# Small ScalarE operations in place of VectorE's, and VectorE's residual add ahead of the row statistics, in a fused graph-attention and feed-forward kernel

## The chip, the cores and the metric

One Trainium2 chip; the kernel runs on one of its cores. The metric is the device time of one execution in microseconds (us). The engines are PE (TensorE, matmuls), DVE (VectorE), ACT (ScalarE), POOL (GpSimd, which also issues the indirect DMAs) and SP (plain DMAs). Each runs its own list of instructions in order and waits on semaphores that the others raise.

## The reference, cut to what matters

```
u  = layernorm(x)                                    # first norm
q, k, v = u@Wq, u@Wk, u@Wv                           # only rows with edges need them
a  = softmax over the edges of a node (k[src].q[dst]) applied to v[src]
z  = layernorm(u + a@Wo) * g1 + b1                   # second statistics
g  = x + layernorm(z + relu(z@W1 + b1)@W2 + b2)      # x1 in the kernel
n  = layernorm(g)                                    # third norm
n_q  = clip(round(n*127/max|n|))                     # per row, integers
h  = relu((n_q @ wup_q) * scale)                     # 512 -> 32, "inner layer"
h3 = clamp(round(h));  h3_q = requantised per row
out = g + (h3_q @ wdown_q) * scale                   # 32 -> 512
```

x has 10,000 rows of 512. There are 2,500 edges.

## The kernel before

**Units.** The rows are handled in units of 256 rows (two tiles of 128 partitions by 512): 30 units of rows without edges, then 10 units with one row for each edge ("edge units"). All units pass through the same pipeline, one step for each unit: in step t the engines work on units t to t-4 at once. `run(n, stage)` in `step` runs a stage for unit t-n. No scheduler is at work: the order on each engine is the order in which the code is written.

**What a unit passes through.** n=0: rows arrive, statistics (`stage_A` or `stage_A_edge`, L313 or L339 and L343; `aggregate`, L320 to L328), reciprocal deviation on POOL (`rows_scale`, L787 and L789), `normalise` on ACT (L617), transpose on PE (L980), `evict_uT` on ACT (L647). n=1: `hidden` on PE (L998), `relu` on ACT (L660, L661), `hidden_low` on DVE (L432), `rows_back` and `ffn` on PE (L1018, L1024), statistics (L349, L356) and `stage_D` on DVE (L363). n=2: `stage_E` (L373) makes g, here called x1, and its row sums; `x1_mean` (L379) makes minus the mean; `square_x1` on ACT (L639) the centred squares and their sums; `stage_F1` (L384) the largest square of each row. n=1 and 2: `powers` on DVE (L390 to L394) gathers six numbers for each row and POOL raises them to -1/2 (L801); `quant_scale` on POOL (L809 to L814) makes from them the scale K and the bias Kb with which `quantise` on ACT (L625) writes integers. n=3: `transpose_xq` and `up` on PE (L955, L965) with `evict_xqT` on ACT between them (L632), then `stage_G` in six parts on DVE (L406 to L419), transpose on PE (L988), `evict_q2T` on ACT (L653), `down` on PE (L1007). n=4: `stage_H` on DVE (L426) adds the result to x1 and POOL scatters the rows (L835).

**The edges' attention** is woven into the steps of the first 30 units, one tenth of it for every three steps. I call these three steps c0, c1 and c2. c0 holds DVE's statistics of gathered rows (L470) and the scores; c1 ACT's copies of the transposed rows (`edge_hT`, L692), for which PE's first projection (L1075) waits; c2 the broadcasts (L1106) with DVE's multiplies and scans (L512, L516). POOL's `edge_scale` (L866 to L871) ends in c0, and ACT's L687 waits for it. Step 30 is the first with an edge unit; its output projection is PE's L1115.

**Where the code fixes the order.** In a step DVE runs A, (H), aggregate, (H), E, `hidden_low`, mean, G1 to G6, statistics, F1, powers, D. PE's `down` waits for D, since both use the banks FB. `stage_H` waits for `down`.

Of the kernel before, what the change touches and what calls it, by code (L numbers as in the profile page):

```python
# [32 lines left out]
def gnn_ffn_kernel(nc, x, src, dst, Wq, Wk, Wv, Wo, ln1_g, ln1_b, ln2_g, ln2_b, W1, b1, W2, b2, w_up, w_down, out):  # L33
# [39 lines left out]
    with es:  # L73
# [11 lines left out]
        neghalf, wsu127 = sb([P, 6]), sb([P, 1])  # L85
# [28 lines left out]
        amx, ascl = sb([P, 2]), sb([P, 2])  # L114
        K, Kb, rs1 = two([P, 2]), two([P, 2]), two([P, 2])
# [33 lines left out]
        amx_s, F_c, K_s, rs1_s = sem("amx_s"), sem("F_c"), sem("K_s"), sem("rs1_s")  # L149
# [91 lines left out]
        def _(dve):  # L241
# [134 lines left out]
            def x1_mean(q, par):  # L376
                u = num(q, par)
                dve.wait_ge(x1_s, 2 * u + 2)
                V.tensor_scalar(m3neg[par][:], xsum[par][:], -1.0 / D, None, ALU.mult).then_inc(m3neg_s, 1)  # L379

# [5 lines left out]
            def powers(q, par, live):  # L386
                t = num(q, par)
                if live(1):
                    dve.wait_ge(S_mv, 2 * t)
                    last = V.tensor_scalar(pw[par][:, 0:2], mv2[1 - par][:, :, 1], EPS, None, ALU.add)  # L390
                if live(2):
                    V.tensor_scalar(pw[par][:, 2:4], ss3[par][:], 1.0 / D, EPS, ALU.mult, ALU.add).then_inc(pw_c, 1)
                    dve.wait_ge(pw_c, t - 1)
                    last = V.scalar_tensor_tensor(pw[par][:, 4:6], pw[par][:, 2:4], EPS * EPS, amx[:], ALU.mult, ALU.max)  # L394
                if live(1) or live(2):
                    last.then_inc(pw_s, 1)

            def stage_G(q, par, n):
                u = num(q, par)
                if n == 1:  # L400
                    dve.wait_ge(up_s, u + 1)
                    dve.wait_ge(rs1_s, u + 1)
                else:
                    dve.wait_ge(G_c, 5 * u + n - 1)
                if n == 1:
                    V.scalar_tensor_tensor(h1[:], SMQ[:, 0:2 * FF].rearrange("p (j f) -> p j f", j=2), 0.0,  # L406
                                           bc_last(rs1[par], FF), ALU.max, ALU.mult).then_inc(G_c, 1)
                elif n == 2:
                    V.tensor_scalar(h3[:], h1[:], wsu127[:, 0:1], 127.0, ALU.mult, ALU.min).then_inc(G_c, 1)
                elif n == 3:  # L410
                    V.tensor_reduce(hmx[:], h3[:], AX.X, ALU.max).then_inc(G_c, 1)
                elif n == 4:
                    V.tensor_scalar(hmc[:], hmx[:], EPS, None, ALU.max).then_inc(G_c, 1)
                elif n == 5:
                    V.tensor_scalar(rs2[par][:], hmc[:], wsd127[:], None, ALU.mult)
                    V.reciprocal(hinv[:], hmc[:]).then_inc(G_c, 1)
                else:
                    at_least(dve, q2_pe, u)
                    V.scalar_tensor_tensor(q2[:], bc_last(hinv, FF), 127.0, h3[:], ALU.mult, ALU.mult).then_inc(q2_s, 1)  # L419
# [15 lines left out]
            def step(q, par, k=None, gaps={}):  # L435
# [4 lines left out]
                if k is None:  # L440
                    run(0, stage_A)
                    gap("stats")
                    run(4, stage_H)
                    run(0, aggregate, k)
                else:
                    run(0, stage_A_edge, k)
                    run(0, aggregate, k)
                    run(4, stage_H)
# [3 lines left out]
                run(2, x1_mean)  # L452
                gap("E")
                for n in range(1, 6):
                    run(3, stage_G, n)
# [98 lines left out]
            def weights_b():  # L554
# [5 lines left out]
                V.tensor_scalar(wsu127[:], ws[:, 0:1], 1.0 / 127.0, None, ALU.mult)  # L560
# [48 lines left out]
        def _(act):  # L609
# [10 lines left out]
            def quantise(q, par):  # L620
                u = num(q, par)
                act.wait_ge(K_s, u + 1)
                at_least(act, xq_pe, u)
                for j in range(2):
                    A.activation(qi[:, j, :], x1[par][:, j, :], ACT.Identity, bias=Kb[par][:, j:j + 1],  # L625
                                 scale=K[par][:, j:j + 1]).then_inc(qm_s, 1)
# [36 lines left out]
            def step(q, par, edge=False, gaps={}):  # L663
# [7 lines left out]
                run(0, normalise, edge)  # L671
                gap("xn")
# [79 lines left out]
        def _(pool):  # L752
# [50 lines left out]
            def quant_scale(u):  # L803
# [379 lines left out]
```

## Time and profile before

| | us |
|---|---|
| median of 3 runs | 740.77 (740.58 to 742.41) |
| the profiled execution, its own time | 745.05 |
| its span, first to last instruction | 743.3 |
| busy: PE, DVE, ACT, POOL | 603.0, 606.7, 435.3, 532.0 |
| mean granted TensorE clock | 0.918 of full |

PE and DVE are each busy for about four fifths of the span; the first 92 us are loading, sorting of edges and the filling of the pipeline. A busy share says only how full an engine is, and not which of them is waited for: in the rows below, [1.26 <-ACT sb L632] behind a row is the idle time ahead of it, and the line of the engine that ended it.

### The profile page before, as it was taken

To read this page: it belongs to the slowest core of one execution; us is meant where nothing else is said; L and a number is where in the kernel's file an instruction comes from. 1 tells how busy PE (TensorE), PEld (TensorE's weight loads), DVE (VectorE), ACT (ScalarE), POOL (GpSimd) and SP (SyncE) were. 2 spreads that over 40 slices of the span, in tenths; PEclk is the share of its full clock that TensorE was granted. 3 is DMA by queue.
4 is the path that set the end of the run, shared out by engine and by line. 5 is a ranking of instruction groups with operands and counts; after the bars stand their busy time and mean duration, and the time that the engine had idled before them with its cause. 6 is when DMAs were issued, how large, how long until landed. Compare 5 with 4: busy or idle time off the path is not lost.

```text
span 743.3 us, 11800 instructions
## 1 busy us (share of the span) xinstructions
PE 603.0 (81%) x3218; PEld 433.5 (58%) x3218; DVE 606.7 (82%) x1615; ACT 435.3 (59%) x803; POOL 532.0 (72%) x664
## 2 busy tenths in 40 slices
PE   0094999999989988989999889889469999999620
PEld 0083777667666766766776667667345555555410
DVE  3404589999899899899897989997987999999861
ACT  0020658577487585585675676865556667676630
POOL 3774577888778778778787788776676777777631
PEclk9997999999899898998998999989869999999765
DMA  6602222213213223223132132223132433423111
GB/s 109 193 5 84 74 62 64 88 57 99 71 57 100 70 92 119 71 73 97 56 98 72 56 99 70 84 85 114 56 114 85 139 114 116 138 95 103 43 44 50
DMA packets 35677, 63.47 MB, mean 85 GB/s; under 512 B 15322, under 2 KB 20442, under 8 KB 35585
## 3 DMA queue, kind: packets, MB, share of 16 engines
q0 software_dynamic: 17280, 51.97, 22.2%
q1 hardware_dynamic: 18344, 10.95, 5.2%
q14 instruction: 38, 0.30, 0.2%
q8 instruction: 15, 0.25, 0.1%
HBM read 37.09 MB, written 21.06 MB: 78 GB/s over the span
## 4 chain that ended last, share of the span: by engine, by line
PE 44%; DVE 20%; issue 16%; ACT 8%; POOL 6%; DMA 3%; DVEq 1%; SPq 1%; ACTq 0%; POOLq 0%
PE bank L1075 16%; PE bank L1115 7%; PE bank L998 6%; PE bank L980 4%; PE bank L1093 3%; DVE sb L426 2%; PE bank L1018 2%; DVE sb L373 2%; ACT sb L632 2%; DVE sb L363 2%; PE bank L1106 1%; PE bank L1007 1%; ACT sb L625 1%; POOL out_dram L835 1%; DVE sb L516 1%
## 5 line engine op out<-in xcount | busy, mean ns | idle before, releaser
L1075 PE MATMUL bank<-sb 128*128 128x256 f32 x640 | 155.4, 400 | 0.7 <-ACT sb L692 0.7
L1075 PEld LDWEIGHTS bank<-sb 128*128 128x128 f32 x640 | 125.6, 201 | 20.3 <-ACT sb L692 1.1
L826 POOL DMA_INDIRECT sb<-in_x_dram,sb x80 | 88.2, 1103 | 30.8 <-issue 27.5
L835 POOL DMA_INDIRECT out_dram<-sb x80 | 83.0, 1037 | 33.4 <-issue 22.8
L625 ACT ACTIVATE sb<-sb 128x512 int16<-128x512 f32 x80 | 60.7, 805 | 69.1 <-POOL sb L812 69.1
L796 POOL TENSOR_TENSOR sb<-sb 128x1024 f32<-128x1024 f32 x40 | 94.4, 2361 | 8.9 <-DVE sb L363 8.9
L647 ACT ACTIVATE sb<-bank,sb 128x256 f32<-128x256 f32 x160 | 77.1, 562 | 21.1 <-PE bank L980 20.7
L998 PE MATMUL bank<-sb 128*96 128x256 f32 x320 | 86.3, 417 | 0.8 <-issue 0.8
L801 POOL TENSOR_TENSOR sb<-sb 128x6 f32<-128x6 f32 x41 | 57.3, 1398 | 34.1 <-DVE sb L394 33.8
L1093 PE MATMUL bank<-sb 128*128 128x256 f32 x320 | 75.7, 390 | 0.8 <-ACT sb L719 0.8
L1115 PE MATMUL bank<-sb 128*128 128x512 f32 x160 | 73.2, 600 | 0.0
L426 DVE SCALAR_TENSOR_TENSOR sb<-bank,sb 128x512 f32<-128x512 f32 x80 | 55.9, 739 | 18.8 <-PE bank L1007 17.5
L998 PEld LDWEIGHTS bank<-sb 128*96 128x96 f32 x320 | 52.8, 175 | 25.6 <-issue 10.4
L1093 PEld LDWEIGHTS bank<-sb 128*128 128x128 f32 x320 | 60.5, 194 | 11.5 <-issue 2.6
L617 ACT ACTIVATE sb<-sb 128x512 f32<-128x512 f32 x80 | 60.8, 807 | 4.5 <-POOL sb L789 3.4
L639 ACT ACTIVATE sb<-sb 128x512 f32<-128x512 f32 x80 | 56.8, 712 | 7.9 <-DVE sb L379 7.4
L373 DVE SCALAR_TENSOR_TENSOR sb<-sb 128x512 f32<-128x512 f32 x80 | 57.8, 759 | 1.9 <-issue 0.5
L687 ACT ACTIVATE sb<-sb 128x512 f32<-128x512 f32 x40 | 29.3, 803 | 46.8 <-POOL sb L871 46.8
L787 POOL TENSOR_TENSOR sb<-sb 128x2 f32<-128x2 f32 x40 | 35.8, 895 | 29.0 <-DVE sb L324 25.5
L363 DVE SCALAR_TENSOR_TENSOR sb<-bank,sb 128x512 f32<-128x512 f32 x80 | 56.2, 743 | 0.3
L859 POOL DMA_INDIRECT sb<-in_x_dram,sb x40 | 39.6, 990 | 23.3 <-issue 11.7
L698 ACT ACTIVATE sb<-bank 128x512 f32<-128x512 f32 x40 | 23.5, 587 | 51.6 <-PE bank L1075 44.8
(180 smaller groups left out, 1248.4 us busy)
## 6 DMA issues: line engine op xcount, KB each, us to landing
sb<-sb SPq DMA_DIRECT2D x10, 512.0 KB, 3.2
sb<-in_x_dram,sb POOLq DMA_INDIRECT x120, 3.6
out_dram<-sb POOLq DMA_INDIRECT x80, 3.0
sb<-in_L_gnn_Wk_dram SPq DMA_DIRECT2D x1, 1024.0 KB, 7.4
sb<-in_L_gnn_Wq_dram SPq DMA_DIRECT2D x1, 1024.0 KB, 9.7
sb<-in_L_gnn_Wv_dram SPq DMA_DIRECT2D x1, 1024.0 KB, 8.6
sb<-in_L_gnn_Wo_dram SPq DMA_DIRECT2D x1, 1024.0 KB, 6.8
sb<-in_dst_dram SPq DMA_DIRECT2D x1, 390.6 KB
```

What stands on the lines that cost most here:

```text
L363: V.scalar_tensor_tensor(sg[:, j, :], FB[j][:], mv2[par][:, j, 0:1], g2_bc[:], ALU.subtract, ALU.mult).then_inc(sg_s, 1)
L373: V.scalar_tensor_tensor(x1[par][:, j, :], sg[:, j, :], pwo[1 - par][:, j:j + 1], xb[par][:, j, :], ALU.mult, ALU.add, accum_out=xsum[par] ...
L426: V.scalar_tensor_tensor(res[par][:, j, :], FB[j][:], rs2[par][:, j:j + 1], x1[par][:, j, :], ALU.mult, ALU.add).then_inc(res_s, 1)
L625: A.activation(qi[:, j, :], x1[par][:, j, :], ACT.Identity, bias=Kb[par][:, j:j + 1], scale=K[par][:, j:j + 1]).then_inc(qm_s, 1)
L647: A.activation(uT[:, k, :], TP[k // 2][:, (k % 2) * ROWS:(k % 2 + 1) * ROWS], ACT.Identity, bias=bln1_col[:, k:k + 1], scale=g1_col[:, k:k ...
L796: G.tensor_tensor(xb[par][:], xin[par][:], bc_rows(bln2_bc, 2), ALU.add).then_inc(xb_s, 1)
L826: G.indirect_dma_start(xin[par][:, j, :], None, x[:, :], bass.IndirectOffsetOnAxis(ap=rows_i[:, 2 * u + j:2 * u + j + 1], axis=0)).then_in ...
L835: G.indirect_dma_start(out[:, :], bass.IndirectOffsetOnAxis(ap=sct_i[:, 2 * u + j:2 * u + j + 1], axis=0), res[par][:, j, :], None, bounds ...
L998: last = T.matmul(SMZ[0:3 * FF, 0:ROWS], w1g[:, k, :, :].rearrange("p c f -> p (c f)"), uT[:, k, :], start=(k == 0), stop=(k == KC - 1))
L1075: last = T.matmul(EB[m % 2][:, side * ROWS:(side + 1) * ROWS], w[:, k, m * P:(m + 1) * P], hT[:, side, k, :], start=(k == 0), stop=(k == K ...
L1093: last = T.matmul(EB[r][:, mm * ROWS:(mm + 1) * ROWS], wv_sb[:, k, m * P:(m + 1) * P], hT[:, 0, k, :], start=(k == 0), stop=(k == KC - 1))
L1115: last = T.matmul(EB[j][:], aC[par][:, c, j * P:(j + 1) * P], wo_sb[:, c, :], start=(c == 0), stop=(c == KC - 1))
```

## The change

- ACT makes minus the mean of x1 itself (was DVE's L379) ahead of its squares, and behind them two operations of 128x2 that prepare the third norm's variance and its floor (was DVE's L392).
- DVE's third `powers` operation now reads the row maxima and this floor; the factor 127 is folded in, so that POOL's power is the scale of the integers. K (L809) goes, and Kb is POOL's first operation behind the power.
- The inner layer's ReLU, DVE's L406 on 128x64, becomes two ACT operations of 128x32 (`hidden_relu`), placed in ACT's step behind `normalise`.
- In steps of edge units DVE runs `stage_H` ahead of `aggregate`.

```
@@ vector, step
                 else:
                     run(0, stage_A_edge, k)
+                    run(4, stage_H)
                     run(0, aggregate, k)
-                    run(4, stage_H)
                 gap("A")
                 run(2, stage_E)
                 run(1, hidden_low)
-                run(2, x1_mean)
                 gap("E")
-                for n in range(1, 6):
+                for n in range(2, 6):
                     run(3, stage_G, n)
@@ vector, powers
                 if live(2):
-                    V.tensor_scalar(pw[par][:, 2:4], ss3[par][:], 1.0 / D, EPS, ALU.mult, ALU.add).then_inc(pw_c, 1)
-                    dve.wait_ge(pw_c, t - 1)
-                    last = V.scalar_tensor_tensor(pw[par][:, 4:6], pw[par][:, 2:4], EPS * EPS, amx[:], ALU.mult, ALU.max)
+                    dve.wait_ge(eps_s, t - 1)
+                    dve.wait_ge(amx_s, t - 1)
+                    last = V.scalar_tensor_tensor(pw[par][:, 4:6], amx[:], 1.0 / 127.0 ** 2, pe3[par][:], ALU.mult, ALU.max)
@@ vector, stage_G
-                if n == 1:
-                    dve.wait_ge(up_s, u + 1)
-                    dve.wait_ge(rs1_s, u + 1)
+                if n == 2:
+                    dve.wait_ge(h1_s, 2 * u + 2)
@@ scalar
             def square_x1(q, par):
                 u = num(q, par)
+                act.wait_ge(x1_s, 2 * u + 2)
+                at_least(act, K_s, u - 1)
+                A.activation(m3neg[par][:], xsum[par][:], ACT.Copy, scale=-1.0 / D).then_inc(m3neg_s, 1)
+                at_least(act, amx_s, u)
                 act.wait_ge(m3neg_s, u + 1)
-                at_least(act, amx_s, u)
                 for j in range(2):
                     A.activation(sq[:, j, :], x1[par][:, j, :], ACT.Square, bias=m3neg[par][:, j:j + 1],
                                  accum_out=ss3[par][:, j:j + 1]).then_inc(sq3_s, 1)
+                act.wait_ge(sq3_s, 2 * u + 2)
+                at_least(act, rs1_s, u - 1)
+                A.activation(pw[par][:, 2:4], ss3[par][:], ACT.Identity, bias=eps_c[:, 0:1], scale=1.0 / D)
+                A.activation(pe3[par][:], ss3[par][:], ACT.Identity, bias=eps_c[:, 1:2],
+                             scale=EPS * EPS / (D * 127.0 ** 2)).then_inc(eps_s, 1)
...
+            def hidden_relu(q, par):
+                u = num(q, par)
+                act.wait_ge(up_s, u + 1)
+                act.wait_ge(rs1_s, u + 1)
+                at_least(act, G_c, 4 * u - 3)
+                for j in range(2):
+                    A.activation(h1[:, j, :], SMQ[:, j * FF:(j + 1) * FF], ACT.Relu,
+                                 scale=rs1[par][:, j:j + 1]).then_inc(h1_s, 1)
@@ scalar, step
                 run(3, evict_xqT)
                 run(0, normalise, edge)
+                run(3, hidden_relu)
                 gap("xn")
                 run(2, square_x1)
@@ gpsimd, quant_scale
                 at_least(pool, rs1_s, u)
-                pool.nop(nofuse=True)
-                G.tensor_scalar(K[par][:], ainv, 127.0, 1.0, ALU.mult, ALU.mult).then_inc(F_c, 1)
+                G.tensor_tensor(Kb[par][:], ainv, m3neg[par][:], ALU.mult).then_inc(K_s, 1)
                 G.tensor_tensor(ascl[:], am, ainv, ALU.mult).then_inc(F_c, 1)
-                pool.wait_ge(F_c, 2 * u + 1)
-                G.tensor_tensor(Kb[par][:], K[par][:], m3neg[par][:], ALU.mult).then_inc(K_s, 1)
-                pool.wait_ge(F_c, 2 * u + 2)
+                pool.wait_ge(F_c, u + 1)
                 G.tensor_tensor(rs1[par][:], ascl[:], r3, ALU.mult).then_inc(rs1_s, 1)
```

Below is DVE's order in a step of an edge unit, from `stage_A_edge` to the second part of G, before (line numbers of before: L426 is H, L320 to L328 the aggregate, L373 E, L379 the mean, L406 and L409 the first two parts of G).

```order
L339 SCALAR_TENSOR_TENSOR sb<-bank,sb 128x512 x2
L343 BN_STATS sb<-sb 128x6 x2
L320 BN_AGGR sb<-sb 128x2 x2
L322 TENSOR_SCALAR sb<-sb 128x2
L328 SCALAR_TENSOR_TENSOR sb<-sb 128x1 x2
L426 SCALAR_TENSOR_TENSOR sb<-bank,sb 128x512 x2
L373 SCALAR_TENSOR_TENSOR sb<-sb 128x512 x2
L432 TENSOR_TENSOR sb<-sb 32x256
L379 TENSOR_SCALAR sb<-sb 128x2
L406 SCALAR_TENSOR_TENSOR sb<-bank,sb 128x64
L409 TENSOR_SCALAR sb<-sb 128x64
```

The same place on DVE after the change (H is now L417, `hidden_low` L423, the second part of G L400).

```order
L339 SCALAR_TENSOR_TENSOR sb<-bank,sb 128x512 x2
L343 BN_STATS sb<-sb 128x6 x2
L417 SCALAR_TENSOR_TENSOR sb<-bank,sb 128x512 x2
L320 BN_AGGR sb<-sb 128x2 x2
L322 TENSOR_SCALAR sb<-sb 128x2
L328 SCALAR_TENSOR_TENSOR sb<-sb 128x1 x2
L373 SCALAR_TENSOR_TENSOR sb<-sb 128x512 x2
L423 TENSOR_TENSOR sb<-sb 32x256
L400 TENSOR_SCALAR sb<-sb 128x64
```

H has left the place between the aggregate and G, and so have the mean and the first part of G; between the aggregate's last row and L400 only E and `hidden_low` remain.

ACT's order in c1, from the relu of the first feed-forward layer (L660) to the squares (L639), before; L692 are the copies of transposed edge rows.

```order
L660 ACTIVATE sb<-bank,sb 96x256
L661 ACTIVATE sb<-bank,sb 32x256
L692 ACTIVATE sb<-bank 128x512 x2
L632 ACTIVATE sb<-bank 128x1024
L617 ACTIVATE sb<-sb 128x512 x2
L692 ACTIVATE sb<-bank 128x512 x2
L639 ACTIVATE sb<-sb 128x512 x2
L713 ACTIVATE sb<-sb 40x512
```

The same place on ACT after the change (L668 and L669 are that relu, L701 the copies, L623 `evict_xqT`, L608 `normalise`, L655 the new ReLU, L629 the mean, L633 the squares, L637 and L638 the sums).

```order
L668 ACTIVATE sb<-bank,sb 96x256
L669 ACTIVATE sb<-bank,sb 32x256
L701 ACTIVATE sb<-bank 128x512 x2
L623 ACTIVATE sb<-bank 128x1024
L608 ACTIVATE sb<-sb 128x512 x2
L655 ACTIVATE sb<-bank,sb 128x32 x2
L701 ACTIVATE sb<-bank 128x512 x2
L629 ACTIVATE sb<-sb 128x2
L633 ACTIVATE sb<-sb 128x512 x2
L637 ACTIVATE sb<-sb 128x2
L638 ACTIVATE sb<-sb 128x2
```

The new ReLU stands ahead of the second pair of copies, and in every step behind `normalise`; the mean and the sums stand around the squares.

POOL behind the power (L801 before, L810 after), before:

```order
L801 TENSOR_TENSOR sb<-sb 128x6
L809 TENSOR_SCALAR sb<-sb 128x2
L810 TENSOR_TENSOR sb<-sb 128x2
L812 TENSOR_TENSOR sb<-sb 128x2
L814 TENSOR_TENSOR sb<-sb 128x2
L796 TENSOR_TENSOR sb<-sb 128x1024
```

and after, where L817 makes Kb, L820 `rs1`, and L805 is the 128x1024 add that was L796.

```order
L810 TENSOR_TENSOR sb<-sb 128x6
L817 TENSOR_TENSOR sb<-sb 128x2
L818 TENSOR_TENSOR sb<-sb 128x2
L820 TENSOR_TENSOR sb<-sb 128x2
L805 TENSOR_TENSOR sb<-sb 128x1024
```

One operation is gone, and Kb has moved from the third place to the first.

## Rows read from the trace of the kernel before

**Rows 1.** Windows: stretch, length, busy us of PE, PEld, DVE, ACT, POOL, clock, DMA.

```profile
92.10:523.20 431.10, 397.21 (x2200) 303.33 (x2199) 389.03 (x1006) 288.53 (x538) 338.16 (x416) 0.94 0.26 80
570.50:700.20 129.70, 118.69 (x596) 68.36 (x594) 124.06 (x340) 87.06 (x160) 94.70 (x118) 0.98 0.33 109
```

**Rows 2.** Timeline of one edge step, DVE: start us, us, engine, line, operation.

```profile
637.38 0.56 DVE L322 TENSOR_SCALAR sb<-sb 128x2 f32<-128x2 f32 x1
...
638.12 1.40 DVE L426 SCALAR_TENSOR_TENSOR sb<-bank,sb 128x512 f32<-128x512 f32 x2
...
639.65 0.75 DVE L373 SCALAR_TENSOR_TENSOR sb<-sb 128x512 f32<-128x512 f32 x1
...
641.64 0.22 DVE L406 SCALAR_TENSOR_TENSOR sb<-bank,sb 128x64 f32<-128x64 f32 x1
...
641.89 0.26 DVE L409 TENSOR_SCALAR sb<-sb 128x64 int16<-128x64 f32 x1
...
646.00 0.16 DVE L392 TENSOR_SCALAR sb<-sb 128x2 f32<-128x2 f32 x1
...
646.20 0.16 DVE L394 SCALAR_TENSOR_TENSOR sb<-sb 128x2 f32<-128x2 f32 x1
```

**Rows 3.** The same step: POOL, and PE's `up` and next `down`.

```profile
634.85 0.19 POOL L809 TENSOR_SCALAR sb<-sb 128x2 f32<-128x2 f32 x1 [0.19 <-POOL sb L801]
...
635.27 0.20 POOL L812 TENSOR_TENSOR sb<-sb 128x2 f32<-128x2 f32 x1
...
635.57 2.35 POOL L796 TENSOR_TENSOR sb<-sb 128x1024 f32<-128x1024 f32 x1
...
638.28 0.70 POOL L787 TENSOR_TENSOR sb<-sb 128x2 f32<-128x2 f32 x1 [0.36 <-DVE sb L328]
...
641.13 0.35 PE L965 MATMUL bank<-sb 128*128 128x32 bf16 x8
...
647.80 0.39 PE L1007 MATMUL bank<-sb 32*128 32x512 bf16 x2 [0.44 <-DVE sb L363]
```

**Rows 4.** Timeline of one c0 step: aggregate, POOL's deviation, `normalise`, the mean.

```profile
460.13 0.15 DVE L324 TENSOR_SCALAR sb<-sb 128x2 f32<-128x2 f32 x1
...
460.36 1.14 POOL L787 TENSOR_TENSOR sb<-sb 128x2 f32<-128x2 f32 x1 [0.17 <-DVE sb L324]
...
461.90 1.52 ACT L617 ACTIVATE sb<-sb 128x512 f32<-128x512 f32 x2 [0.24 <-POOL sb L789]
...
462.10 0.59 DVE L379 TENSOR_SCALAR sb<-sb 128x2 f32<-128x2 f32 x1
```

**Rows 5.** Groups by line: count, then busy us, mean ns | idle before.

```profile
L653 ACT ACTIVATE sb<-bank 64x128 bf16<-64x128 int16 x40 | 10.7, 268 | 32.0 <-PE bank L988 31.9
L639 ACT ACTIVATION_READ_ACCUMULATOR sb<-sb 128x1 f32 x80 | 15.1, 188 | 0.0
```

**Rows 6.** Timelines of c1 steps: ACT and PE's first projection; two other steps' L660.

```profile
220.16 0.47 ACT L660 ACTIVATE sb<-bank,sb 96x256 fp32r<-96x256 f32 x1 [0.77 <-PE bank L998]
...
427.94 0.47 ACT L660 ACTIVATE sb<-bank,sb 96x256 fp32r<-96x256 f32 x1 [2.45 <-PE bank L998]
...
480.31 1.06 ACT L692 ACTIVATE sb<-bank 128x512 f32<-128x512 f32 x2
...
481.46 3.68 PE L1075 MATMUL bank<-sb 128*128 128x256 f32 x16
```

**Rows 7.** Timeline of a c2 step: PE's hidden layer, ACT's relu, PE's last broadcast.

```profile
387.82 1.67 PE L998 MATMUL bank<-sb 128*96 128x256 f32 x7
...
389.99 0.46 ACT L660 ACTIVATE sb<-bank,sb 96x256 fp32r<-96x256 f32 x1
...
395.70 0.79 PE L1106 MATMUL bank<-sb 40*128 40x512 f32 x1 [0.29 <-DVE sb L516]
```

**Rows 8.** PE's `down` behind one c0 step, and behind step 27.

```profile
473.54 0.39 PE L1007 MATMUL bank<-sb 32*128 32x512 bf16 x2 [2.00 <-DVE sb L363]
...
537.89 0.61 PE L1007 MATMUL bank<-sb 32*128 32x512 bf16 x2 [4.88 <-DVE sb L363]
```

More of the change, by code:

```diff
@@ L84, in gnn_ffn_kernel @@
         wsum, ws, wsr, wsd127 = sb([P, 2]), sb([P, 2]), sb([P, 2]), sb([P, 1])
-        neghalf, wsu127 = sb([P, 6]), sb([P, 1])
+        neghalf = sb([P, 6])
         dst_i, nxt_i, src_i, gdst_i, lastrow_i = (sb([P, ETILES], I32) for _ in range(5))
@@ L113, in gnn_ffn_kernel @@
         xsum, m3neg, ss3 = two([P, 2]), two([P, 2]), two([P, 2])
-        amx, ascl = sb([P, 2]), sb([P, 2])
-        K, Kb, rs1 = two([P, 2]), two([P, 2]), two([P, 2])
+        amx, ascl, eps_c, pe3 = sb([P, 2]), sb([P, 2]), sb([P, 2]), two([P, 2])
+        Kb, rs1 = two([P, 2]), two([P, 2])
         h1, h3 = sb([P, 2, FF]), sb([P, 2, FF], I16)
@@ L148, in gnn_ffn_kernel @@
         x1_s, m3neg_s, sq3_s = (sem(n) for n in ("x1_s", "m3neg_s", "sq3_s"))
-        amx_s, F_c, K_s, rs1_s = sem("amx_s"), sem("F_c"), sem("K_s"), sem("rs1_s")
+        amx_s, F_c, K_s, rs1_s, h1_s, eps_s = (sem(n) for n in ("amx_s", "F_c", "K_s", "rs1_s", "h1_s", "eps_s"))
         qm_s, xq_pe, xqT_s, up_s = sem("qm_s"), sem("xq_pe"), sem("xqT_s"), sem("up_s")
@@ L374, in stage_E @@
                                            ALU.mult, ALU.add, accum_out=xsum[par][:, j:j + 1]).then_inc(x1_s, 1)
[L376 to L379, printed above, removed]
             def stage_F1(q, par):
@@ L399, in stage_G @@
                 u = num(q, par)
-                if n == 1:
-                    dve.wait_ge(up_s, u + 1)
-                    dve.wait_ge(rs1_s, u + 1)
-                else:
[L404 to L409, printed above, removed]
+                if n == 2:
+                    dve.wait_ge(h1_s, 2 * u + 2)
+                else:
+                    dve.wait_ge(G_c, 4 * u + n - 2)
+                if n == 2:
+                    V.tensor_scalar(h3[:], h1[:], ws[:, 0:1], 127.0, ALU.mult, ALU.min).then_inc(G_c, 1)
                 elif n == 3:
@@ L526, in _ @@
             V.memset(neghalf[:], -0.5)
+            V.memset(eps_c[:, 0:1], EPS)
+            V.memset(eps_c[:, 1:2], EPS ** 3 / 127.0 ** 2)
             for t in pw:
@@ L559, in weights_b @@
                 V.reciprocal(wsr[:], ws[:])
-                V.tensor_scalar(wsu127[:], ws[:, 0:1], 1.0 / 127.0, None, ALU.mult)
                 V.tensor_scalar(wsd127[:], ws[:, 1:2], 1.0 / 127.0, None, ALU.mult).then_inc(set_v, 1)
@@ L625, in quantise @@
                     A.activation(qi[:, j, :], x1[par][:, j, :], ACT.Identity, bias=Kb[par][:, j:j + 1],
-                                 scale=K[par][:, j:j + 1]).then_inc(qm_s, 1)
+                                 scale=pwo[par][:, 4 + j:5 + j]).then_inc(qm_s, 1)
             def evict_xqT(q, par):
```

## The prediction, made before the changed kernel ran

> **What bounds the kernel now.** I read first the windows: in the long stretch with the edges' attention PE is busy 397.21 of 431.10 us and DVE 389.03, in the ten edge steps PE 118.69 and DVE 124.06 of 129.70 [rows 1]. Neither has room, so every handoff between them can decide, and I went step by step through the timelines. In the ten edge steps (129.70 / 10 = 12.97 us each) DVE never waits for anyone, and PE's `down` waits for DVE's D by 0.44 [rows 3]: both go round in the same time. In the attention steps three chains share the limit. In c0 PE's `down` waits for D, 2.00 us in the step shown [rows 8]: DVE's order decides. In c1 PE's first projection, L1075, starts 0.09 behind the end of ACT's second pair of copies (480.31 + 1.06 = 481.37, then 481.46 [rows 6]): ACT decides. In c2 PE decides, but for two short waits [rows 7]. In steps 26 and 27 DVE alone decides (PE waits 4.88 [rows 8]).
>
> **What the change removes.** In an edge step, on DVE: the first part of G, 641.89 - 641.64 = 0.25; the third-norm operation of `powers`, whose place 0.20 ahead of L394 the last one now takes (646.00 for 646.20); the mean, about 0.1; and 0.40 of L322, which takes 0.56 where another such operation takes 0.16 and ends at 637.94, as POOL's L796 does (637.92): with H ahead of it, it comes later than that [rows 2, 3]. On POOL Kb moves up to K's place, 635.27 - 634.85 = 0.42 earlier, and one operation of 0.15 to 0.27 goes [rows 3]. In c0 the mean costs more, because it took 0.59 beside POOL (462.10 [rows 4]); 0.5 of that comes back, with G and `powers` 0.95.
>
> **What it adds on ACT.** The ReLU pair of 128x32 is not in the trace. From above it is bounded by two operations of 64x128 of 0.27 (0.54), from below by two steps of what even the 128x1 accumulator read takes, less overlap (0.30) [rows 5]. I take 0.42 for the pair and 0.06 for the handoff to DVE. The mean and the two sums, some 0.6 with their waits, stand behind it around the squares; what hides them is that F1 comes over 2 us after G2 on DVE and `uT` is wanted only by PE's hidden layer a step later. Without that cover they would cost 0.6 a step.
>
> **The new wait, in the edge steps.** G2 on DVE now waits for the ReLU; the ReLU stands behind `normalise` of the newest unit on ACT; that waits for POOL's deviation; that waits for the aggregate on DVE. It is not `up` that is late (PE ends it at 641.48, 0.4 ahead of where G2 stood) [rows 2, 3]. Before, DVE had H, E and `hidden_low` to do between its aggregate and G. H is now ahead of the aggregate, and what remains is E and `hidden_low`. The c0 step has just this order and shows both sides: from the aggregate's end at 460.28 to the end of `normalise`, 461.90 + 1.52 = 463.42, are 3.14 us, and DVE has done E and `hidden_low` after 1.82 (462.10) [rows 4]. With the ReLU and the handoff G2 can start 3.14 + 0.48 = 3.62 behind the aggregate: DVE stands still for 1.8. Queued behind G2 are G3 to G6, the statistics, F1, `powers` and D, for which `down` waits.
>
> One price in that chain depends on who runs beside it. POOL's L787 takes 0.70 in the edge step shown, where it starts beside H, and 1.14 in c0, where it starts as E does [rows 3, 4]. After the change E stands there in the edge steps also. The Trainium skill (SBUF — State Buffer, Who interferes with whom) has a rule for this: a VectorE instruction with two inputs in SBUF contends with a GpSimd instruction that reads SBUF, one with a single SBUF input does not; E has two, H one. By it 1.14 is to be taken, by the edge row alone 0.70, and the stall would be 0.44 shorter.
>
> The round of an edge step: from G2 to the end of the next aggregate DVE needs now 12.97 - (641.89 - 638.20) = 9.28. To this comes H, 1.32 net of overlap, and off go 0.20 and 0.40: 10.00 [rows 2]. With 3.62 the round is 13.62, 0.65 more than 12.97. PE's own round is below both, since it waits 0.44 for D of 13.1. Ten steps, the first with a little slack: **+6.3**. With L787 at 0.70 and the ReLU at 0.30 it would be 0.65 - 0.44 - 0.12 = 0.09 a step, +1; with the pair at 0.54, +7.5.
>
> **The attention steps.** c1 runs eight times. The ReLU pair stands ahead of the second pair of copies, so L1075 starts 0.42 later in each: -8 x 0.42 = 3.4 lost. c0's DVE chain gets shorter by 0.95, but ACT must not be late for c1: in five of the eight its copies of the edges, which wait for POOL's `edge_scale`, leave no gap ahead of L660, and DVE's gain then ends in a wait. In three L660 waited for PE (0.77 and 2.45 are the ends [rows 6]), and there 0.77 + 0.95 + 0.95 = 2.7 is gained; two of the five get 0.2 each from POOL's shorter `quant_scale` (0.4). Together **+0.3**. In c2 half of the eight steps look like [rows 7]: PE's hidden layer ends at 387.82 + 1.67 = 389.49, ACT's relu starts at 389.99, 0.46 later than the usual 0.04, because `quantise` waited for Kb; and the last broadcast waits 0.29 for DVE's scan, which a late L322 had delayed. Kb comes 0.42 earlier and DVE is ahead: four times 0.6 and four times 0.15, **-3.0**. Steps 26 and 27, DVE's own: 0.45 each, **-0.9**. In the last steps, a chain from engine to engine, Kb gives 0.42 and the ReLU's detour takes about as much: 0, within 0.5 either way.
>
> **The sum** is made against the profiled execution (745.05; its span is 743.3): +6.3 + 0.3 - 3.0 - 0.9 = +2.7. That execution is 4.3 above the median of the runs; a difference carries over, so 740.77 + 2.7 = **743.5**. What a measurement of this kernel can tell from no change is 0.3%, 2.2 us.
>
> **The rivals.**
> (a) The edge steps stay at PE's pace (faster). If the ReLU is with DVE within about 1.2 us of its being ready, the shorter DVE list (0.95 a step) covers it, and the steps fall to PE's own 12.97 - 0.1: that is the point from which it decides. For it speaks L787 at 0.70 and a short ReLU. Then -1.0 there and the attention's -3.6: 740.77 - 4.6 = 736.2. Against it stands c0's row of 1.14.
> (b) The stall comes and the attention gives nothing: POOL's and ACT's chains, gapless in five of eight rounds, swallow c2's gain also. +6.3 + 0.3, less 0.9: 746.5.
> (c) The ReLU costs ACT more than I take. The Trainium skill (ScalarE: Activation LUTs, Rules for kernel authors) sends relu to VectorE and budgets about 0.3 us for an operation with a pointer bias and 0.83 ns an element; by it the pair would be an estimated 0.65. As a mechanism of this kernel, with each of the two at what the 64x128 operation takes and 0.1 of gap, 0.64 instead of 0.42 [rows 5]: 0.22 more in ten edge steps and eight c1 steps, +4.0, 747.5.
>
> **Chances.** Forecast 0.45 (741.5 to 745.5), (a) 0.25, (b) 0.18, (c) 0.12. The range holds all but the outer half of (a) and of (c): 736.5 to 747.5. Faster by over 0.3% (below 738.5): nearly all of (a), 0.24. Same: a little of (a) and the lower part of the forecast, 0.28. Slower: the rest, 0.48.
>
> **What would show it.** Edge steps: G2's line on DVE waits for ACT's ReLU line, ten times, 1.8 each (1.2 or less under (a)); the step is 13.6; L787's successor takes 1.1 to 1.2 in edge steps; L322's is back at 0.17. c1: the first projection waits for the copies 0.4 more, and DVE's saved time in c0 turns up as PE idle ahead of it. c2: the relu stands at the usual 0.04 behind the hidden layer. I am wrong if ACT gets to `normalise` sooner than POOL's rows of c0 say, or if the clock's slow stretches (mean 0.94 in the attention [rows 1]) fall elsewhere: one of them in a DVE-bound step instead of a PE-bound one is worth a us or two.

## The result, and the profile after

| | before | after |
|---|---|---|
| median of 16 runs each, us | 740.97 (738.88 to 743.26) | 736.50 (733.26 to 745.11) |
| ratio, 95% interval | | 0.9943 (0.9922 to 0.9964) |
| profiled execution, its span | 745.05, 743.3 | 733.53, 731.8 |
| its mean granted TensorE clock | 0.918 | 0.942 |

The change makes the kernel faster by 0.6%, where I had forecast slower by 0.4%. One run of after, of 745.11 us at a granted clock of 0.923, is over 1.5% above the fastest and is left out wherever runs are compared below. The changed kernel's page, busy times and granted clock in 40 slices:

```profile
span 731.8 us, 11973 instructions
PE 583.5 (80%) x3218; PEld 421.4 (58%) x3218; DVE 577.8 (79%) x1496; ACT 470.4 (64%) x1003; POOL 524.6 (72%) x624
PEclk9995999999999999999999989999789999999855
```

The two stretches of [rows 1], in the changed kernel (columns as there):

```profile
92.60:507.60 415.00, 380.63 (x2200) 292.71 (x2199) 371.25 (x932) 310.55 (x661) 333.28 (x391) 0.99 0.26 83
553.10:688.50 135.40, 117.37 (x596) 67.91 (x595) 116.00 (x310) 95.30 (x211) 93.28 (x109) 0.99 0.31 105
```

The edge steps went from 129.70 to 135.40 us, +5.7. The attention stretch went from 431.10 to 415.00, with its granted clock from 0.94 to 0.99. DVE is busy for 17.8 us less in it and ACT for 22.0 more. Both executions are single ones, though, and the profiled one of before had a lower clock (0.918) than the mean of its kernel's runs (0.925): the medians are 4.5 apart, the spans 11.5.

**The edge step.** DVE, ACT, POOL and PE in two neighbouring edge steps of the changed kernel. L417 is now `stage_H`, L400 is G2, L655 the ReLU, L608 `normalise`, L796 POOL's first deviation operation, L1013 `down`:

```profile
622.53 1.40 DVE L417 SCALAR_TENSOR_TENSOR sb<-bank,sb 128x512 f32<-128x512 f32 x2
...
624.23 0.35 DVE L328 SCALAR_TENSOR_TENSOR sb<-sb 128x1 f32<-128x1 f32 x2
624.59 0.75 DVE L373 SCALAR_TENSOR_TENSOR sb<-sb 128x512 f32<-128x512 f32 x1
...
626.06 0.41 DVE L423 TENSOR_TENSOR sb<-sb 32x256 fp32r<-32x256 f32 x1
628.20 0.25 DVE L400 TENSOR_SCALAR sb<-sb 128x64 int16<-128x64 f32 x1 [1.73 <-ACT sb L655]
...
638.47 0.75 DVE L373 SCALAR_TENSOR_TENSOR sb<-sb 128x512 f32<-128x512 f32 x1 [0.20 <-issue]
...
641.34 0.25 DVE L400 TENSOR_SCALAR sb<-sb 128x64 int16<-128x64 f32 x1 [0.97 <-ACT sb L655]
...
626.30 1.52 ACT L608 ACTIVATE sb<-sb 128x512 f32<-128x512 f32 x2 [1.67 <-POOL sb L798]
627.73 0.44 ACT L655 ACTIVATE sb<-bank,sb 128x32 f32<-128x32 f32 x2
...
624.66 1.25 POOL L796 TENSOR_TENSOR sb<-sb 128x2 f32<-128x2 f32 x1 [1.46 <-DVE sb L328]
...
638.35 0.71 POOL L796 TENSOR_TENSOR sb<-sb 128x2 f32<-128x2 f32 x1 [1.46 <-DVE sb L328]
...
633.85 0.39 PE L1013 MATMUL bank<-sb 32*128 32x512 bf16 x2 [1.27 <-DVE sb L363]
```

This is the stall as forecast: H stands ahead of the aggregate, DVE ends `hidden_low` at 626.06 + 0.41 = 626.47 and stands until 628.20, because the ReLU waits behind `normalise`, and that for POOL. Against [rows 3] PE's `down` now waits 1.27 for D instead of 0.44. The waits of the ten edge steps, in total, times and longest, say the same:

```profile
DVE sb L400 <- ACT sb L655: 15.8, 10, 1.7
...
PE bank L1013 <- DVE sb L363: 13.8, 10, 3.9
```

The price in POOL depends on who starts first. In eight of the ten steps E (L373) starts 0.07 to 0.17 us ahead of L796, and L796 takes 1.15 to 1.25; in the other two E starts 0.12 behind it, and L796 takes 0.71. The stall is 1.73 in the one kind and 0.97 in the other.

**c1.** PE's hidden layer (L1004), ACT's relu behind it (L668), and PE's first projection (L1081, was L1075) in a c1 step:

```profile
359.68 1.97 PE L1004 MATMUL bank<-sb 128*96 128x256 f32 x8
...
362.88 0.46 ACT L668 ACTIVATE sb<-bank,sb 96x256 fp32r<-96x256 f32 x1
...
365.88 1.52 ACT L608 ACTIVATE sb<-sb 128x512 f32<-128x512 f32 x2
367.31 0.44 ACT L655 ACTIVATE sb<-bank,sb 128x32 f32<-128x32 f32 x2
367.64 1.07 ACT L701 ACTIVATE sb<-bank 128x512 f32<-128x512 f32 x2
...
368.77 3.72 PE L1081 MATMUL bank<-sb 128*128 128x256 f32 x16
```

The ReLU pair takes 0.44 (I took 0.42) and stands ahead of the second pair of copies, behind whose end the projection again starts at once (368.71, 368.77), as in [rows 6]. The relu starts 1.23 us behind the end of the hidden layer here (359.68 + 1.97 = 361.65, then 362.88), because ACT is still busy with other work. In five of the eight c1 steps it starts 0.78 to 1.23 behind; in the kernel before it was 0.04 to 0.18 in seven of eight. So what c0 gives back ends in part in a wait of c1, as the prediction said. In the c2 steps the relu now starts 0.04 to 0.18 behind the hidden layer, where it had been up to 0.49 late: that sign came too.

**Steps and rounds.** From the start of one step's hidden layer on PE to the next, in steps wholly at full clock: c0 15.0 us (before 15.6 to 16.4), c1 16.9 to 17.3 (15.8 to 15.9), c2 15.7 (15.8 to 17.2). A round of three steps is some 47.9, and was 47.8 to 49.2. But two of the rounds were much longer before. For them I show a kernel that differs from before only in the place of `stage_H`, since its execution has these rounds at full clock. An ordinary round and a long one, in windows:

```profile
335.95:384.33 48.38, 43.82 (x261) 33.59 (x260) 46.06 (x120) 33.91 (x64) 39.82 (x47) 1.00 0.27 83
384.33:436.56 52.23, 44.42 (x260) 33.49 (x260) 47.23 (x121) 34.28 (x64) 40.83 (x51) 1.00 0.26 83
```

DVE at one place of its loop: in step 8, where the loop is entered, then in step 20, in the long round, with the `down` (L1007) that waits for it:

```profile
198.16 1.28 DVE L313 BATCH_NORM_STATS2 sb<-sb 128x6 f32<-128x512 f32 x2
...
398.72 1.41 DVE L363 SCALAR_TENSOR_TENSOR sb<-bank,sb 128x512 f32<-128x512 f32 x2
402.17 1.28 DVE L313 BATCH_NORM_STATS2 sb<-sb 128x6 f32<-128x512 f32 x2 [2.04 <-issue]
404.58 1.41 DVE L426 SCALAR_TENSOR_TENSOR sb<-bank,sb 128x512 f32<-128x512 f32 x2 [1.13 <-issue]
...
420.32 0.39 PE L1007 MATMUL bank<-sb 32*128 32x512 bf16 x2 [2.42 <-DVE sb L363]
```

DVE stands twice in one step and waits for nobody, 3.17 us in all. DVE's attention loop has a body of six steps, and by the code its three passes begin in steps 8, 14 and 20 (POOL's code has no loop there). L313 starts without any idle time in step 8, where the loop is entered, and behind a pause in steps 14 and 20: the pauses stand at the two backward jumps. It is so in all eleven executions with the loop. The DMA view of the pause before 402.17 (window 400.13 to 402.17) has a transfer of the instruction queue in it:

```profile
q14 instruction: 1, 0.01, 0.9%
```

In each of the 22 pauses such a transfer of 8 KB starts between 0.28 us ahead of the pause and 0.93 behind its start, and DVE goes on 1.9 to 2.4 us after it started; where the loop is written out (below), none lies at these places. The Trainium skill (Runtime: NRT & Kernel Launch, Instruction fetch mechanics) says that a taken branch whose target has not been fetched stops the engine until it is; the trace agrees, with this transfer beside the 2.04 us, though the view does not name the engine that it is for. With 46 of 48.4 us busy, DVE has no room for 3.2. In the changed kernel, DVE at the first of the two jumps (step 14):

```profile
291.35 1.41 DVE L363 SCALAR_TENSOR_TENSOR sb<-bank,sb 128x512 f32<-128x512 f32 x2
295.13 1.29 DVE L313 BATCH_NORM_STATS2 sb<-sb 128x6 f32<-128x512 f32 x2 [2.37 <-issue]
...
298.69 0.75 DVE L373 SCALAR_TENSOR_TENSOR sb<-sb 128x512 f32<-128x512 f32 x1 [0.54 <-issue]
```

The windows, that round first:

```profile
279.03:329.02 49.99, 45.29 (x260) 35.00 (x260) 44.11 (x111) 36.75 (x79) 39.89 (x48) 0.97 0.27 84
329.02:376.99 47.97, 44.00 (x261) 33.61 (x260) 44.03 (x111) 37.58 (x81) 40.32 (x48) 1.00 0.28 87
```

The pauses are still there, 2.9 us, but DVE has 44.0 to do instead of 46 to 47, and the round is 50.0. 3.4 us of it at half clock (1.2 instead of 2.4 GHz) account for 0.9: its c1 took 17.2, the like one six steps later 16.3 at full clock.

### The profile page after: what moved, and what is told of

The parts are those of the page before. It is cut to its first block, busy times and chain, and to the rows that moved or that the text cites. A ratio compares the mean times of both kernels' runs of the same rounds, so it can differ in the third digit from the quotient of the medians.

```text
span 731.8 us, 11973 instructions
## 1 busy us (share of the span) xinstructions
PE 583.5 (80%) x3218; PEld 421.4 (58%) x3218; DVE 577.8 (79%) x1496; ACT 470.4 (64%) x1003; POOL 524.6 (72%) x624
## 4 chain that ended last, share of the span: by engine, by line
PE 36%; DVE 19%; issue 19%; ACT 11%; POOL 8%; DMA 3%; SPq 1%; DVEq 1%; ACTq 0%; POOLq 0%
PE bank L1081 16%; PE bank L1121 5%; PE bank L1004 5%; PE bank L1099 3%; DVE sb L363 3%; DVE sb L417 2%; POOL out_dram L841 2%; ACT sb L608 2%; ACT sb L701 2%; PE bank L986 2%; PE bank L1013 2%; ACT sb L696 2%; ACT sb L616 2%; DVE sb L349 1%; DVE sb L373 1%
## 5 line engine op out<-in xcount | busy, mean ns | idle before, releaser
L1081 PE MATMUL bank<-sb 128*128 128x256 f32 x640 | 148.1, 386 | 2.3 <-ACT sb L701 2.1
L1081 PEld LDWEIGHTS bank<-sb 128*128 128x128 f32 x640 | 120.1, 192 | 20.7 <-ACT sb L701 4.5
L832 POOL DMA_INDIRECT sb<-in_x_dram,sb x80 | 82.6, 1033 | 30.9 <-issue 27.7
L805 POOL TENSOR_TENSOR sb<-sb 128x1024 f32<-128x1024 f32 x40 | 94.5, 2362 | 5.2 <-DVE sb L363 5.1
L1004 PE MATMUL bank<-sb 128*96 128x256 f32 x320 | 84.0, 409 | 0.7 <-issue 0.7
L810 POOL TENSOR_TENSOR sb<-sb 128x6 f32<-128x6 f32 x41 | 57.2, 1395 | 29.9 <-DVE sb L389 29.6
L1099 PE MATMUL bank<-sb 128*128 128x256 f32 x320 | 76.7, 395 | 0.8 <-ACT sb L728 0.8
L608 ACT ACTIVATE sb<-sb 128x512 f32<-128x512 f32 x80 | 60.8, 807 | 15.7 <-POOL sb L798 14.8
L1099 PEld LDWEIGHTS bank<-sb 128*128 128x128 f32 x320 | 61.3, 196 | 11.7 <-issue 2.3
L796 POOL TENSOR_TENSOR sb<-sb 128x2 f32<-128x2 f32 x40 | 40.0, 999 | 38.8 <-DVE sb L324 24.5
L1004 PEld LDWEIGHTS bank<-sb 128*96 128x96 f32 x320 | 51.9, 172 | 24.8 <-issue 10.4
L417 DVE SCALAR_TENSOR_TENSOR sb<-bank,sb 128x512 f32<-128x512 f32 x80 | 55.9, 740 | 11.8 <-PE bank L1013 11.8
L633 ACT ACTIVATE sb<-sb 128x512 f32<-128x512 f32 x80 | 57.1, 715 | 3.6
L373 DVE SCALAR_TENSOR_TENSOR sb<-sb 128x512 f32<-128x512 f32 x80 | 57.2, 751 | 1.7 <-issue 1.4
L865 POOL DMA_INDIRECT sb<-in_x_dram,sb x40 | 39.6, 989 | 22.8 <-issue 11.7
L349 DVE BATCH_NORM_STATS2 sb<-bank 128x6 f32<-128x512 f32 x80 | 51.5, 686 | 0.4 <-PE bank L1030 0.4
```

What stands on the lines that cost most here:

```text
L417: V.scalar_tensor_tensor(res[par][:, j, :], FB[j][:], rs2[par][:, j:j + 1], x1[par][:, j, :], ALU.mult, ALU.add).then_inc(res_s, 1)
L608: A.activation(xn[:, j, :], rows[:, j, :], ACT.Identity, bias=Rm[par][:, j:j + 1], scale=R[par][:, j:j + 1]).then_inc(xn_s, 1)
L805: G.tensor_tensor(xb[par][:], xin[par][:], bc_rows(bln2_bc, 2), ALU.add).then_inc(xb_s, 1)
L832: G.indirect_dma_start(xin[par][:, j, :], None, x[:, :], bass.IndirectOffsetOnAxis(ap=rows_i[:, 2 * u + j:2 * u + j + 1], axis=0)).then_in ...
L1004: last = T.matmul(SMZ[0:3 * FF, 0:ROWS], w1g[:, k, :, :].rearrange("p c f -> p (c f)"), uT[:, k, :], start=(k == 0), stop=(k == KC - 1))
L1081: last = T.matmul(EB[m % 2][:, side * ROWS:(side + 1) * ROWS], w[:, k, m * P:(m + 1) * P], hT[:, side, k, :], start=(k == 0), stop=(k == K ...
```

## The experiments

Each is timed beside the kernel before on the same chip; "before" is its median there. The mean granted clock is that over a kernel's runs. After: 736.5 (736.1 without the run of 745.11), clock 0.939 (15 runs). Before: 741.5, clock 0.925 (72 runs of all comparisons).

### The order undone, the rest kept

```
-                    run(4, stage_H)
                     run(0, aggregate, k)
+                    run(4, stage_H)
```

> The changed kernel with stage_H behind aggregate again in edge steps, all else as changed. My stall theory: between the aggregate and G2 DVE has H to do again, L796's ReLU chain is ready in time, and the edge step falls from 13.54 us to 12.8 to 13.0; ten steps, so about 6 us off the changed kernel (730.5). Rival: the edge steps' 0.57 us comes from ACT's longer list as such, not from the order; then the step stays at 13.3 or more and the time within 2 us of 736.5.

Measured: 731.48 us (before 741.77), ratio 0.9858 (0.981 to 0.9906, without a run of 738.35; the median of the others is 730.3), clock 0.933. Windows of its attention and edge stretches:

```profile
92.72:513.69 420.97, 388.47 (x2201) 298.20 (x2200) 371.81 (x932) 311.13 (x661) 334.21 (x391) 0.97 0.26 82
559.18:687.48 128.30, 118.18 (x596) 69.23 (x594) 118.09 (x310) 96.47 (x211) 93.20 (x110) 0.98 0.33 111
```

Its timeline in an edge step, DVE's G2 and POOL's L796:

```profile
630.46 0.26 DVE L400 TENSOR_SCALAR sb<-sb 128x64 int16<-128x64 f32 x1 [0.39 <-ACT sb L655]
...
626.82 0.71 POOL L796 TENSOR_TENSOR sb<-sb 128x2 f32<-128x2 f32 x1 [0.35 <-DVE sb L328]
```

With H between aggregate and E the stall falls from 1.73 to 0.39 and the edge steps from 135.4 to 128.3; L796, now beside H, takes 0.71. The stall comes from the order together with the ReLU on ACT.

### The order alone, in the kernel before

```
-                    run(0, aggregate, k)
                     run(4, stage_H)
+                    run(0, aggregate, k)
```

> The kernel before with only stage_H ahead of aggregate in edge steps. By my theory the order costs only together with the ReLU on ACT: G1 on DVE does not wait for normalise, L322 loses its 0.4 us beside POOL's add, and the edge step is 12.8 to 13.0 (12.97 before); the total within 2 us of before. Rival: the order alone costs, because normalise and the transposes get late; edge steps 13.3 or more, 743 to 746.

Measured: 740.51 us (before 741.77), ratio 0.998 (0.9957 to 1.0003). Edge steps 129.85. The order alone costs nothing: without a ReLU behind `normalise` nothing on DVE waits for the aggregate early.

### The ReLU back on DVE, in both orders

```
+                if n == 1:
+                    V.scalar_tensor_tensor(h1[:], SMQ[...], 0.0, bc_last(rs1[par], FF), ALU.max, ALU.mult)
...
-                run(3, hidden_relu)
```

> The changed kernel with the inner layer's ReLU back on DVE (one operation of 128x64), the rest as changed. At full clock its steps should be shorter than the changed kernel's: c1 by 1.2 to 1.5 us, an edge step 12.8 to 13.0 instead of 13.54, some 14 us in all. Clock theory: PE's gaps in c1 are gone, the half-clock stretches come back, and of the 14 us less than half is left: 731 to 740. Rival without the clock: 722 to 727.

> The changed kernel with the ReLU back on DVE and stage_H behind aggregate again: the order's own part. Where the ReLU does not wait for normalise the order should matter only through L322's 0.4 us beside POOL's add, and PE bounds the edge step at 12.8 anyway: within 1.5 us of 724.7. Rival (the order is worth something by itself): 2 us or more above it.

Measured: new order 724.73 us (before 741.77), ratio 0.9783 (0.9751 to 0.9814), clock 0.939; old order 725.42 (before 741.62), ratio 0.9795 (0.9769 to 0.982). Windows of the first: attention, an ordinary round, and one with DVE's pause, both at full clock:

```profile
92.17:506.11 413.94, 379.62 (x2200) 292.39 (x2200) 376.48 (x956) 302.59 (x612) 334.17 (x391) 0.99 0.27 83
229.89:277.86 47.97, 43.69 (x261) 33.66 (x260) 45.04 (x114) 36.19 (x75) 40.21 (x48) 1.00 0.29 88
277.86:326.87 49.01, 43.79 (x261) 33.63 (x260) 44.86 (x114) 35.67 (x74) 39.70 (x46) 1.00 0.27 84
```

So the ReLU on ACT costs 11.8 us by the medians, at the same mean granted clock as the changed kernel. The spans of the two profiled executions differ by 8.9 (731.8 and 722.9): the edge steps hold 7.2 (135.4 to 128.2), the last steps 1.2 (43.3 to 42.1) and the attention 1.1 (415.0 to 413.9, with equal time at half clock); the stretch between takes 1.0 away. The other 2.9 stand in no stretch: the profiled execution of after, 733.5, was 3.0 below its median. The theory that the half-clock stretches would come back was wrong (clock 0.939), and the rival without the clock right. The order is worth nothing here either.

### The ReLU later on ACT, in the old order

```
                 run(0, normalise, edge)
-                run(3, hidden_relu)
                 gap("xn")
+                run(3, hidden_relu)
```

> The changed kernel with the order of before in edge steps (as in the run that gave 731.5) and ACT's ReLU pair behind the second pair of edge copies instead of ahead. c1's first projection comes 0.44 us earlier. If the ReLU hurts through that: 726 to 729. If a full-clock round of three steps is held at 47.9 us by something else: within 1.5 us of 731.5.

Measured: 730.51 us (before 741.62), ratio 0.9849 (0.9804 to 0.9894). c1 steps are 0.35 shorter (16.5), and the time is that of the old order within 1 us. That the first projection starts earlier is worth nothing: the rival was right.

### The 127 back on POOL; the mean and the variance back on DVE

Both start from the variant with the ReLU on DVE.

```
+                G.tensor_scalar(K[par][:], ainv, 127.0, 1.0, ALU.mult, ALU.mult)
```

```
+                V.tensor_scalar(m3neg[par][:], xsum[par][:], -1.0 / D, None, ALU.mult)
...
+                    V.tensor_scalar(pw[par][:, 2:4], ss3[par][:], 1.0 / D, EPS, ALU.mult, ALU.add)
```

> The changed kernel with the ReLU on DVE and, besides, the factor 127 back on POOL (K, then Kb, both waits of before): Kb 0.4 us later in every step. If the shorter POOL chain is where the gain is, most of the 17 us to before come back: 732 or more. If DVE's shorter list is where it is: 726 to 729, of which 1 us in the last steps.

> The changed kernel with the ReLU on DVE and, besides, the third norm's mean and variance operation back on DVE (two operations of 128x2 a step). If DVE's shorter list is where the gain is (the mean took 0.59 us beside POOL's products in c0, and DVE is last where it jumps back at the end of its loop, 2.3 us without instructions in every second round): 730 to 736, the rounds with the jump 1.5 to 2.5 us longer. If POOL's chain: 724 to 727.

Measured beside 741.62: 729.02 us, ratio 0.9841 (0.9814 to 0.9869), clock 0.939; and 733.13, ratio 0.9901 (0.9873 to 0.993), clock 0.932. The shorter POOL chain is worth 4.3 us (3.6 against the old order, which ran on the same chip; the two intervals just touch): with the old one the last steps take 43.7 instead of 42.1, c0 15.7 instead of 15.3 and c2 16.3 instead of 16.1, and the edge steps the same. DVE's two small operations are worth 8.4, a part of it with the lower clock. The first result lies at the upper edge of the range expected for DVE's shorter list, the second inside it: DVE's list is the larger part of the gain, POOL's chain the smaller. The same round with the pause, with DVE's mean and variance:

```profile
282.88:334.85 51.97, 45.71 (x260) 34.63 (x260) 46.27 (x120) 37.24 (x70) 41.92 (x51) 0.97 0.27 83
```

1.4 us more DVE work make this round 3.0 longer (some 0.9 of it through 3.4 us at half clock, as above), more than the 1.5 to 2.5 expected.

### DVE's loop written out

```
-            with dve.Fori(2, M_ITERS // 2) as h:
+            for h in range(2, M_ITERS // 2):
```

> The kernel before, with VectorE's loop over the attention rounds written out (no backward branch; same instructions). Theory: the two rounds in which VectorE jumps back (2.3 us without an instruction) are VectorE-bound, 52.0 us at full clock against 48.0 for the others; without the jump they fall to 48 to 49.5, so 5 to 8 us go: 734 to 737 beside 741.5. Rival: those rounds are long for another reason and the pause is hidden, as my prediction took it: within 1.5 us of before, 740 to 743.

> The changed kernel with VectorE's attention loop written out. Theory: the shorter VectorE list had already absorbed most of the two pauses (rounds of 49.0 and 49.6 against 47.9), so only 1 to 3 us go: 733.5 to 735.5 beside 736.5. The difference of the two unrolled kernels is then what the change is worth without the pauses: after minus before near 0 (-3 to +1), by my prediction's sum +2.7. Rival: the pause costs the same in both kernels, 5 to 8 us here too: 729 to 731.

> The variant with ReLU back on VectorE, and VectorE's attention loop written out. Theory: as in the changed kernel 1 to 3 us, 722 to 724 beside 724.7. Rival: 5 to 8 us, 717 to 720.

> As the last one, with ScalarE's and TensorE's attention loops written out too. Theory: their pauses lie in other waits, so nothing beyond the last: within 1 us of it, 721 to 724. Rival: each engine's backward branch costs on its own, 2 to 4 us more: 718 to 721.

Measured beside 741.72:

| loop written out in | us | ratio, 95% interval | clock | with the loop |
|---|---|---|---|---|
| before | 736.21 | 0.9932 (0.9904 to 0.9959) | 0.928 | 741.7 |
| after | 733.96 | 0.9869 (0.983 to 0.9907) | 0.941 | 736.5 |
| ReLU on DVE | 719.68 | 0.9706 (0.9668 to 0.9743) | 0.946 | 724.7 |
| the same, ACT and PE too | 719.25 | 0.969 (0.9655 to 0.9724) | 0.947 | 724.7 |

DVE at the same place (step 20) in before, loop written out:

```profile
397.95 1.41 DVE L363 SCALAR_TENSOR_TENSOR sb<-bank,sb 128x512 f32<-128x512 f32 x2
399.27 1.27 DVE L313 BATCH_NORM_STATS2 sb<-sb 128x6 f32<-128x512 f32 x2
```

The pause is gone, and it was not hidden: it cost before 5.5 us. In the changed kernel it costs 2.5 by the medians, as the theory has it; but by the ratios (0.9943 and 0.9869) it is 5.5, with intervals of about 3 us each way, and the third kernel gained 5.0: both are the rival's number. That the changed kernel absorbs more of the pause is what the rounds show; the timed runs do not settle it: after is 0.57% faster than before with the loops and 0.63% without, and a part absorbed by after alone would make this lead shrink. ACT's and PE's loops cost nothing that can be measured.

### The granted clock

Two theories for the higher clock of the changed kernels were left: by chance, or because PE now stands longer in c1. Idle copies on ACT put that pause into before:

```
+                for j in range(n):
+                    A.activation(spare[:, j, :], ident[:, 0:FF], ACT.Copy)
```

> The kernel before with two idle ACT copies of 128x32 ahead of the second pair of edge copies in c1: only work added, on the chain that PE's first projection waits for, 0.4 us in each of eight c1 steps. Clock theory (the changed kernel is faster because PE is granted full clock through nearly all of the attention stretch, which its gaps in c1 bring about): fewer half-clock stretches than before, and the kernel 1 to 10 us faster although it does more. Rival (the clock is incidental, the gain is in DVE's shorter list): 2 to 4 us slower.

> The kernel before, with six idle copies of 128x32 on ScalarE ahead of the second pair of edge copies in each c1 step, so that TensorE's first projection starts some 0.7 us later there (two such copies made it 0.22), c1 16.5 us long instead of 15.8. They compute nothing that is used. Theory (the pause of TensorE in c1 is what gives the changed kernels their higher granted clock): mean granted clock 0.935 or more over the runs, and the time no more than 2 us above before, 740 to 744, though 8 times 0.7 us was added. Rival (the clock has nothing to do with it): clock 0.925 to 0.929 and the time 1 to 5 us above before, less what the next step takes back.

> The same six idle copies, with VectorE's attention loop written out as well (736.2 us and a clock of 0.928 without the copies). Theory: clock 0.938 or more, time 732 to 737. Rival: clock 0.926 to 0.931, time 737 to 741.

Measured: two copies 741.86 us (before 741.77), ratio 0.9996 (0.9971 to 1.0021), clock 0.927. Six copies 744.26 (before 740.52), ratio 1.0059 (1.0037 to 1.0081), clock 0.923; with the loop written out 741.59, ratio 1.0009 (0.9991 to 1.0027), clock 0.927. c1 is 16.5 to 16.6, 0.7 longer, and the clock did not rise: a pause of this size in c1 is not the cause. The kernel with the ReLU on DVE has c1 steps of the same 16.5, and 0.939. Six copies cost 3.7 and 5.4 us (the second against 736.2 without them); two cost nothing, which neither theory had.

What the many runs do show is how time and clock go together. Straight lines through each kernel's runs: before, 72 runs, 2.7 us less for 0.01 more of clock (0.7 either way); after, 15 runs, 5.5 less (1.0 either way). By clock:

| mean granted clock of the run | before, mean us (runs) | after, mean us (runs) | after, ReLU on DVE |
|---|---|---|---|
| 0.915 to 0.922 | 743.7 (18) | | |
| 0.922 to 0.931 | 741.0 (47) | | |
| 0.931 to 0.936 | 738.7 (7) | 739.8 (3) | |
| 0.936 to 0.941 | | 737.8 (6) | 725.5 (4) |
| 0.941 to 0.947 | | 734.2 (6) | 724.7 (1) |

At the one level that both kernels reached, the changed one is not faster (three runs against seven). Its gain comes with the higher clock; which of the two brings the other about, no run shows. The rounds suggest a reason for the two slopes: while PE runs at half clock, DVE's longer list of before catches up unseen (its c0 steps 10, 16 and 22 take 15.6 behind a c2 at half clock and 16.4 otherwise, though step 7 takes 16.2 either way; in the changed kernel, with the loop or without, such a c0 takes 14.6 to 14.8 instead of 14.9 to 15.0), so before loses less to such a stretch and gains less from its absence.

## Why the prediction was wrong

**The edge steps: right.** Forecast: +6.3, a step of 13.62, a stall of 1.8. Measured: +5.7, 13.54, 1.73 (0.97 where L796 took 0.71). The rule that I took from the Trainium skill (SBUF — State Buffer, Who interferes with whom) is borne out in eight of ten steps, with 1.15 to 1.25; in the two steps where POOL's operation was the first to start it took 0.71, as beside H. Rival (a) needed that in every step, and the edge steps at PE's pace; its time, 736.2, is what was measured, but by luck: they got 5.7 longer, and the gain came from elsewhere. Undoing the order took 7.1 us off the edge steps.

**ReLU on ACT: right in size.** 0.44 for 0.42. Rival (c) is excluded, and with it its price of 0.64. By the estimate from the Trainium skill (ScalarE: Activation LUTs, Rules for kernel authors) it would have been 0.65; the trace disagrees. What that page advises, ReLU on VectorE, was the faster choice here: moving it back gave 11.8 us, not because the operation is dear but for the place in which it waits. I had priced that place for the edge steps and c1 alone.

**c0 and c1: right in kind.** c1 became longer by more than forecast (about 1.4 in place of 0.4), c0 shorter by about 1.2; the projection starts behind the copies, and c0's gain ends in part in a wait of c1, as forecast.

**The step that failed** is the attention's term of the sum, +0.3 for c0 and c1 and -3.0 for c2, together -2.7, which I sized from the ordinary rounds and from c2's late Kb. Adding up the rounds of steps 3 to 23, each step taken from an execution that has it at full clock, gives about -7 to -7.5 us instead. Of this the two rounds with DVE's pause hold 5.5 (about 51.9 and 52.2 became 49.0 and 49.6), and the five ordinary ones some 2, near the forecast. I had not looked for pauses that no engine ends. In the profiled execution of before both of those rounds hold 10.2 us at half clock, so that the pause looked covered, and I read as ordinary what that execution alone showed: it had 47.8 us at half clock in the attention stretch, where the profiled executions of the order alone and of the two idle copies had 24 and 20. So what the sum put at nothing is DVE's pause of 1.8 to 3.4 us at each of the two jumps, on an engine with some 2 us to spare in a round. Written out, the loop gave before 5.5 us.

**The second thing left out** is the clock. I named it as a risk of a us or two for one stretch; over the runs it is 0.939 against 0.925, worth 3.6 us along the line of before and 7.3 along that of after. The sum at full clock is +5.7 (edge) + 0.2 (last steps) - 7.5 - 0.6 (steps 26 and 27; forecast -0.9) = -2.2, and steps 2, 24, 25 and 28, which are not in it, add some 0.6; the medians have -4.5, and the rest goes with the clock. At the one equal level of the table, below full clock, the difference is +1.1 instead. The two causes overlap, since half clock hides the pause, and can't be added exactly; how the miss divides between them stays open. "A difference carries over" from that execution to the median was therefore wrong: it does so only where both kernels lose alike to a stretch at half clock.

**What stays open.** Why the changed kernels are granted a higher clock. It is higher in every kernel with less work on DVE (0.925 before, 0.932 with DVE's mean and variance left, 0.939 after), but not in step with it: the order undone has DVE's work of after and 0.933. Six idle copies that lengthen PE's pause in c1 do not raise it, and no run isolates another cause. Also open is whether the changed kernel really absorbs a part of DVE's pause: the rounds say so, and the timed runs with the loop written out do not settle it.

The best version leaves the ReLU on DVE and writes DVE's loop out: 719.68 us, 2.9% faster than before, with ACT's and PE's loops written out 719.25.

## What to carry to other kernels

Look in the trace for idle time that no engine ends, at a loop's backward jumps, on every engine that is nearly full: it can cost its whole length there (5.5 us in the kernel before, for 5.2 us of pauses), and in such a round a change that frees the engine can be worth more than its own duration. When moving an operation to another engine, price the place where it will queue, not the operation: 0.44 us of ReLU behind `normalise` in each step cost 12 us in all. And make the sum at full clock, then compare runs at equal granted clock; a single profile with much half clock can hide the steps in which another engine decides.

## What the runs showed of the hardware

- DVE stood 1.78 to 2.86 us at each backward jump of its six-step loop (11 executions, 22 jumps), and up to 1.15 more right behind it, with a transfer of the instruction queue at each; it did not stand at the loop's entry, and with the loop written out (5 executions) there was no pause.
- L796 took 1.15 to 1.25 us when E had started 0.07 to 0.17 ahead of it, and 0.71 when it had itself started 0.12 ahead of E (ten edge steps of one execution, and the same ten with the loop written out).
- Over the runs, 0.01 more of mean granted clock went with 2.7 us less in one kernel and 5.5 less in another that computes the same.
